# Last scan batch of a state-space layer: both products of a step added on TensorE, an expert's gathers, one-hots and scatters in another order

**Trace summary.** How to read it: one execution, slowest core, us unless ns; L and a number is a source line. 1 busy time by engine, 2 the same in 40 slices (tenths; PEclk the granted TensorE clock), 3 DMA queues, 4 the chain that set the end, 5 groups by cost and what they waited for, 6 DMA issues and landing times.

```text
span 682.6 us, 12896 instructions
## 1 busy us (share of the span) xinstructions
PE 546.2 (80%) x3447; PEld 405.4 (59%) x3448; DVE 508.9 (75%) x1205; ACT 338.5 (50%) x809; POOL 455.8 (67%) x551
## 2 busy tenths in 40 slices
PE   3598987689899899989876789890376999999990
PEld 2433335457576667767554456580345779999990
DVE  7647678999999989999997652234766776666664
ACT  1755768656566746556722334320474654444430
POOL 3205693989999989998987687787125653555450
PEclk9999998999999999999998789986587989999995
DMA  7998000010000000000300433546961121222206
GB/s 239 188 299 255 0 6 0 1 62 1 1 1 0 0 0 0 0 0 0 124 0 12 120 87 126 163 131 205 336 222 36 49 62 49 55 55 61 54 25 184
DMA packets 55018, 54.84 MB, mean 80 GB/s; under 512 B 7743, under 2 KB 44182, under 8 KB 53952
## 3 DMA queue, kind: packets, MB, share of 16 engines
q1 hardware_dynamic: 49584, 42.57, 20.8%
q0 software_dynamic: 5392, 11.76, 6.5%
HBM read 34.24 MB, written 21.12 MB: 81 GB/s over the span
## 4 chain that ended last, share of the span: by engine, by line
PE 43%; DVE 26%; POOL 11%; issue 9%; ACT 6%; DMA 3%; DVEq 1%; SPq 0%; ACTq 0%; POOLq 0%
DVE arena L507 9%; PE bank L1401 6%; PE bank L1388 6%; POOL expert_rows L1910 6%; PE bank L1038 5%; PE bank L1040 4%; PE bank L1007 4%; POOL bd L1845 3%; DVE arena L470 2%; PE bank L1079 2%; PE bank L977 2%; PE bank L1243 1%; DVE bn L313 1%; DVE hbuf L684 1%; PE bank L1025 1%
## 5 line engine op out<-in xcount | busy, mean ns | idle before, releaser
L507 DVE TENSOR_TENSOR_SCAN arena<-bank,arena 128x256 f32<-128x256 f32 x256 | 160.9, 666 | 6.9 <-issue 5.1
L1857 POOL TENSOR_TENSOR arena<-arena 128x256 f32<-128x256 f32 x128 | 100.1, 785 | 28.8 <-DVE arena L470 23.7
L1535 ACT ACTIVATE arena<-delta,nega 128x256 f32<-128x256 f32 (+1 forms) x256 | 108.0, 499 | 8.8 <-DVE delta L428 7.0
L1038 PE MATMUL bank<-bd,xnw 128*128 128x258 f32 x256 | 85.0, 414 | 23.4 <-DVE arena L507 19.2
L1960 POOL DMA_INDIRECT pair_rows<-w1b,xnT x48 | 50.4, 1049 | 58.0 <-DVE w1b L766 50.1
L1007 PE MATMUL bank<-arena,ident 128*128 128x256 f32 x256 | 78.4, 390 | 9.9 <-POOL arena L1857 6.4
L470 DVE SCALAR_TENSOR_TENSOR arena<-arena,inva,bank 128x256 f32<-128x256 f32 x192 | 82.5, 455 | 0.1
L1836 POOL TENSOR_TENSOR bd<-cfs,btok 128x258 f32<-128x258 f32 x128 | 77.4, 625 | 0.0
L1040 PE MATMUL bank<-bd,xnw 128*128 128x256 f32 x256 | 77.2, 383 | 0.0
L1038 PEld LDWEIGHTS bank<-bd,xnw 128*128 128x128 f32 x256 | 43.1, 191 | 49.5 <-DVE arena L507 24.9
L1518 ACT ACTIVATE hbuf<-bank,inva 128x256 f32<-128x256 f32 x64 | 26.8, 470 | 76.3 <-PE bank L1025 76.1
(11 more groups left out here) (291 smaller groups left out, 1082.6 us busy)
## 6 DMA issues: line engine op xcount, KB each, us to landing
expert_rows<-bd SPq DMA_DIRECT2D x8, 1024.0 KB, 9.7
xnT<-expert_rows SPq DMA_DIRECT2D x4, 1024.0 KB, 4.9
bd<-in_w SPq DMA_DIRECT2D x4, 1024.0 KB, 13.2
arena<-in_w SPq DMA_DIRECT2D x4, 1024.0 KB, 14.2
slots_in<-bd POOLq DMA_DIRECT2D x1, 3120.0 KB, 23.1
xnT<-slots_in SPq DMA_DIRECT2D x48, 65.0 KB, 1.8
xnw<-expert_rows SPq DMA_DIRECT2D x3, 1024.0 KB, 6.3
bd<-in_w SPq DMA_DIRECT2D x8, 256.0 KB, 4.0
```

Of the source, the lines that this page charges most:

```text
L507: m = V.tensor_tensor_scan(zb[:, s % 8, r, :], dw_bank(par, s)[:, r * L:(r + 1) * L], abar[:, s % 8, r, :], 0.0, ALU.add, ALU.mult)
L1038: pe.matmul(o[:, :, 0:P + 1], xT[:, par, 0, h * P:(h + 1) * P], bd[:, par, 0, 2 * n2:2 * n2 + 2, :], start=True, stop=False, skip_group_ch ...
L1535: m = nc.scalar.activation(abar[:, s % 8, r, :], delta[:, h, bass.ds(b * L, L)], ACT.Exp, scale=negs[:, h, n:n + 1])
L1857: nc.gpsimd.tensor_tensor(zb[:, s % 8, 0, :], zb[:, s % 8, 0, :], zb[:, s % 8, 1, :], ALU.add).then_inc(S["q_ready"], 1)
```

**Starting point.**

- median of 3 runs: 685.23 us (685.01 to 686.56)
- the profiled execution, its own time: 684.48 us
- its span, first to last instruction: 682.6 us
- busy in the span: PE, DVE, ACT, POOL: 546.2, 508.9, 338.5, 455.8 us
- mean granted TensorE clock: 0.939

**Reference program.**

```python
# the scans: state of 16 components for each of 256 channels, H = A_bar*H + U along 256 tokens
def step(H, inp):
    Ab_t, U_t, C_t = inp
    H = Ab_t * H + U_t
    y_t = jnp.einsum('bn,bdn->bd', C_t, H)
    return (H, y_t)
# the experts: each of 8 picks its 512 best of the 2048 tokens
scores = softmax(xt @ Wr)
G, idx = top_k(scores.T, 512)
h = gelu(einsum('ekd,edh->ekh', xt[idx], W1) + b1)
X_e = einsum('ekh,ehd->ekd', h, W2) + b2
out = zeros((2048, 128)).at[idx].add(G[..., None] * X_e)
```

**Patch.** In the last batch, from step 4 on, POOL no longer adds the two products. It still multiplies the second row where n2 is odd, and doesn't wait for the products where n2 is even. PE's new `y_both(s)` adds both rows into Y with two matmuls in place of the one of `y_sum`, and waits for DVE's products (`p_ready`) and, where n2 is odd, POOL's (`z_ready`).

POOL issues the four gathers of expert 0 in steps 5, 7, 8 and 9, those of expert 1 in steps 11, 12, 13 and 15. In the kernel before, those of expert 1 came behind the batch. DVE makes three one-hots in the batch (steps 1, 2, 7 instead of two in steps 1 and 3) and three lists (steps 5, 6, 11 instead of two in steps 9 and 13); PE compacts in steps 4, 5, 9 instead of 4 and 10. The one-hot of expert 3 takes the place that expert 2's had behind the batch, and its buffer; expert 2's goes to the buffer of expert 0. POOL's scatters come two experts later in its order: gather(2), ..., gather(6), put(0), gather(7), put(1), put(2), ..., put(7).

```diff
-                    if last and s in (1, 3):
-                        one_hot(s // 2)
-                    if last and s in (9, 13):
-                        indices(s // 10)
+                    if last and s in (1, 2, 7):
+                        one_hot((1, 2, 7).index(s))
+                    if last and s in (5, 6, 11):
+                        indices((5, 6, 11).index(s))
...
-            one_hot(2)
+            one_hot(3)
...
-            for e in range(AHEAD, E0):
+            for e in range(3, E0):
                 indices(e)
...
+            def y_both(s):
+                n2, h = s // 2, s % 2
+                pe.wait_ge(S["p_ready"], 7 * 16 + s + 3)
+                if n2 % 2:
+                    pe.wait_ge(S["z_ready"], 7 * 8 + 2 * (s // 4) + s % 2 + 1)
+                for r in range(2):
+                    m = pe.matmul(Y[:, h * L:(h + 1) * L], ident[:, :], zb[:, s % 8, r, :], start=False, stop=(s == 15 and r == 1),
+                                  skip_group_check=True)
+                m.then_inc(S["p_free"], 1)
...
-                    if s >= YLAG:
+                    if not more and s - YLAG >= Y_BOTH:
+                        y_both(s - YLAG)
+                    elif s >= YLAG:
                         y_sum(b, s - YLAG)
...
-                    if not more and s in (4, 10):
-                        compact(s // 10)
+                    if not more and s in (4, 5, 9):
+                        compact((4, 5, 9).index(s))
...
             for s in range(16 - YLAG, 16):
-                y_sum(7, s)
+                y_both(s)
...
             turn_rows(0)
-            compact(2)
+            compact(3)
             up0(0)
-            compact(3)
+            compact(4)
             turn_rows(1)
-            compact(4)
+            compact(5)
             up0(1)
-            compact(5)
+            compact(6)
             pe.wait_ge(S["dve_done"], 7)
             down0(0)
-            compact(6)
+            compact(7)
             turn_rows(2)
-            compact(7)
...
-                    pool.wait_ge(S["p_ready"], b * 16 + s + 3)
+                    both = not more and s >= 4
+                    if s // 2 % 2 or not both:
+                        pool.wait_ge(S["p_ready"], b * 16 + s + 3)
...
-                    elif s >= 12:
-                        gather(0, s - 12)
+                    elif s in (5, 7, 8, 9, 11, 12, 13, 15):
+                        k = (5, 7, 8, 9, 11, 12, 13, 15).index(s)
+                        gather(k // 4, k % 4)
...
-            for q in range(4):
-                gather(1, q)
...
-                if e > 3:
-                    put(e - 4)
-            for e in range(E0 - 4, E0):
+                if e > 5:
+                    put(e - 6)
+            for e in range(E0 - 6, E0):
                 put(e)
```

More of the change, by code:

```diff
@@ L177, in layer_pair @@
         hot = [f[:, o:o + NT * P // 2].bitcast(BF16).rearrange("p (t r) -> p t r", t=NT) for f, o in
-               [(xnT, 0), (xnT, NT * P // 2)] + [(arena, NT * P // 2 * k) for k in range(E0 - 2)]]
+               [(xnT, 0), (xnT, NT * P // 2), (xnT, 0)] + [(arena, NT * P // 2 * k) for k in range(1, E0 - 2)]]
         w1e = [w1b[:, e % 2, :] if e % 6 < 2 else bdf[:, 1024 * e - 2048:1024 * e - 1536] for e in range(E0)]
@@ L999, in down @@
                 m.then_inc(S["dn_ready"], 1)
+            Y_BOTH = 4
             def y_sum(b, s):
@@ L1855, in main @@
                                                 ).then_inc(S["z_ready"], 1)
-                        pool.wait_ge(S["z_ready"], b * 8 + 2 * (s // 4) + s % 2 + 1)
-                    nc.gpsimd.tensor_tensor(zb[:, s % 8, 0, :], zb[:, s % 8, 0, :], zb[:, s % 8, 1, :], ALU.add
-                                            ).then_inc(S["q_ready"], 1)
+                        if not both:
+                            pool.wait_ge(S["z_ready"], b * 8 + 2 * (s // 4) + s % 2 + 1)
+                    if not both:
+                        nc.gpsimd.tensor_tensor(zb[:, s % 8, 0, :], zb[:, s % 8, 0, :], zb[:, s % 8, 1, :], ALU.add
+                                                ).then_inc(S["q_ready"], 1)
                     if more:
```

**Estimate beforehand.** No engine is always busy; the expert stage was taken as bound by POOL's DMA count times their spacing. Terms -5.0 - 1.5 - 0.4 - 0.6 + 0.4 = -7.1 us, from 685.23 to 678.1 us; range 675.6 to 681.2.

**After the run.** Change in run time: -1.2%.

The changed kernel takes 677.24 us (median of 5 executions, 675.68 to 682.82), the kernel before beside it 686.56 us (685.01 to 688.87). The ratio is 0.9877, 95% interval 0.9853 to 0.9902: 8.4 us faster (6.7 to 10.1). In a second series of 7 executions it was 676.92 us against 686.85, ratio 0.9851 (0.9826 to 0.9876), that is 10.2 us (8.5 to 12.0). The ratio is estimated from all the executions and is not the quotient of the two medians, which are 9.3 and 9.9 us apart. The forecast was 7.1 us and 678.1 us, from a median of before of 685.23 us; here the kernel before had 686.56 and 686.85.

The account below looks back on a forecast made before the run.

Parts of the forecast that it names:

- A: Expert stage: expert 2's four gathers run before the first list, leaving 52 DMAs on POOL's chain; -5.0 us.
- B: Expert stage: four one-hots instead of five lie beside POOL's chain and lengthen gathers; -1.5 us.
- C: Last batch: longer in front by a one-hot and a list, tail 3.0 us instead of 6.1; -0.4 us net.
- D: Between last sum and first list: busier PE may keep 2.4 GHz for projection and transposes; -0.6 us (0 to -1.6).
- E: Last batch: PE's doubled sums cost nothing, 1.9 us a step against DVE's 1.79, with 2 us of cover.
- F: Expert stage: scatters two experts later, free while each scaled expert is ready; +0.4 us (0 to 2).
- three signs of its being wrong: DVE waits for PE in steps 8 to 15; line 1910 waits for DVE; the 52 DMAs take over 84 us.
- (1): Expert stage: slower landings make scatters of experts 4 to 7 wait, +2 to +4 us, 681.2 us; chance 0.13.
- (2): Last batch: a half-clock stretch puts PE behind over two steps, +1.5 us, 679.6 us; chance 0.10.
- (3): Last batch: PE stays at 1.2 GHz from step 9 to 15, net +4, 689 us; chance 0.04.
- (4): Expert 2's gathers are held and end 3 us past the first list, 681.1 us; chance 0.04.
- (5): Clock stays full to the list and the batch's tail is at its short end: -9.3, 675.9 us; chance 0.07.

Follow-up runs that it names:

- first profile: Profile of the changed kernel's slowest execution in its first series, 682.82 us; that series had median 677.24 us, ratio 0.9877.
- third profile: The changed kernel unaltered, profiled once more for its TensorE clock: one execution, 674.15 us.
- The experiment that shortens the wait: Changed kernel with expert 1's compaction one step later on PE and its list two steps later on DVE: 677.5 us, ratio 0.9867.
- four unused matmuls: Changed kernel plus four matmuls nobody reads, two behind the last sum and two behind the last projection: 677.64 us, ratio 0.9873.
- second profile: The changed kernel unaltered, run again as the yardstick: median 676.92 us, ratio 0.9851.
- expert 2 held: Changed kernel, but POOL issues expert 2's gathers only when expert 3's list is there: 684.36 us, ratio 0.9966.
- row sums late: Changed kernel with each DVE row sum behind the scaling of a later expert, row_sum(e - 3) behind gated(e): 676.66 us, ratio 0.9869.

**Why the prediction was right.**

Term by term, from the first profile of the changed kernel; the third profile is named where it differs.

- **A, -5.0:** 52 DMAs, spacing 1.25 and 1.27, expert 2's gathers in the idle time. Held back they cost 6.9 us of chain, 1.8 of which are slower scatters beside row sums.
- **B, -1.5:** the long gathers beside one-hots took 2.26, 2.87, 2.94 and 2.47 us, 6.8 more than four of 0.94; the five of before (2.26, 2.90, 2.90, 2.38 and 2.50 us) 8.2 more. That is -1.5, read from the rows; no run has this part alone. The one at 393.61 ends at 396.48, 0.83 us behind the one-hot that began at 393.37; the other three end 0.81 or 0.82 behind theirs. The Trainium skill (SBUF — State Buffer, two separate sides) says of another DVE instruction, a `tensor_copy`, that it blocks a DMA issued by GpSimd until about 115 ns past its end. The trace shows such DMAs held up by the one-hot too; when the block ended it doesn't show, only when the DMA instruction did.
- **C, -0.4:** the batch is 3.00 us longer (2.7 forecast), the tail 3.10 shorter (3.1 forecast): -0.1. The way to it was as told: two products of POOL in 1.86 us, which alone take 0.73 each, beside line 479.
- **D, -0.6:** this is the term that was mis-sized. It is +0.1 in two profiles and -2.4 in the third. I put the full clock at -1.6 because DVE's additions behind the transposes seemed to take as long as ever. At half clock they were waiting for PE each time (the first profile has 1.39, 0.17, 0.17 and 0.16 us before them, the kernel before 1.79, 0.17 and 0.17), and at full clock four of them run in 2.48 us with one wait of 0.39 ahead. And I took a mean of two states where each execution has one.
- **E, nothing:** DVE didn't wait for PE in the last batch, though PE's margin was thinner than the 2 us I wrote: the input of step 14 is ready at 371.48 us and scanned from 372.84, 1.36 us later. I had seen that compact(1) waits for the first list, but not that PE stands for 5.03 us there, nor that it is at half clock from 347.7 to 357.9 us; it then ran without idle from 354 us to the end of the tail. The experiment that shortens the wait shows that the wait cost nothing in the tail. The third profile has the half clock at other places, from about 340.1 to 346.9 and from 350.3 to 353.7 us, with the same batch and tail (37.99 and 2.99 us), and in neither does DVE wait for PE in the batch, so the half clock cost nothing there either.
- **F, +0.4:** one wait of 1.06 us, 0.76 over the usual gap, ahead of expert 4's first scatter. With it the chain is 7.08 us shorter, where A, B and F make 6.1; the rest is mostly the scatters beside row sums, which took 13.58 us and in the trace of before 14.77. I had written that these cost the same as before.

The prediction named three signs of its being wrong. DVE waiting for PE in steps 8 to 15 did not come, and the 52 DMAs took 83.3, 83.4 and 83.7 us in the three profiles, just under the 84 named. The third did come: the scatters of line 1910 (1926 in the changed kernel) wait for DVE in all three profiles. F had a price that covers it, so the sum stands, but by its own words this part of the picture was wrong: POOL does wait once for a scaled expert.

The sum was -7.1 and the stage of the first profile gives -7.13, with the clock low to the list. That they meet so closely is partly luck: the chain gave 1.0 us more than its terms, C and D together 1.0 less, and the stages of the three profiles have -7.1, -6.2 and -9.0. The ratios gave 8.4 and 10.2 us: the third profile, with the clock full, has -9.0 in the same stage, 2.4 of it from D. Whether the executions behind the median mostly had the full clock can't be seen without their profiles, but of the eleven profiles of kernels with the changed tail eight had 7.35 to 7.64 us to the list and three 9.54 to 10.07 (five and three without the four unused matmuls), which points that way. The eight are of executions of 674.15 to 681.18 us, the three of 682.60 to 690.53, and of the twelve executions in the two series only three took more than 682 us. The kernel before has one profile, with half clock in this place; how often it has the full clock there isn't known, so the price of D in the medians is not shown.

Of the rivals, (1), the ring, showed as the 0.76 us above; taking the row sum out of it changed nothing. (2) and (3) needed PE to hold DVE up; PE was at half clock in the batch, from 347.7 to 357.9 us, but the doubled sums began only when it was back (363.10), and DVE went on. (4) did not happen: 4.27 us of idle, or 1.84 at full clock, were left. (5) is what the full clock gives: -9.3 forecast, -9.0 in the third profile. I gave it 0.07, too little: the medians (677.24 and 676.92) lie between its 675.9 and the forecast's 678.1.

**What to carry to other kernels.**

Where a chain of DMAs issued by GpSimd bounds a stage, count the DMAs behind the last thing that releases it, and issue ahead what fits in the idle time before that; what fits depends on the shorter of the idle times the executions show, here 1.84 us and not 4.27. Making room on an engine (adding on PE) and using the room (gathers on POOL) gained 2.6 and 4.0 us alone and 8 to 10 together, so an undone part prices the interaction too. A term that depends on the clock is two cases with a price each, not a mean.

**What the runs showed that I had not expected.**

- The TensorE clock differs between executions of one kernel in stretches with the same work. From 100 to 150 us the mean granted clock was 0.83 in the changed kernel's second profile and 0.97 in its third, and the first one-hot came at 339.35 and 335.52 us.
- A row sum beside a scatter costs what the moment makes of it: 1.9 to 3.1 us for a DMA of 0.97. The six of them took 13.6, 13.7 and 13.6 us in the changed kernel's three profiles, 14.8 before, 15.4 with expert 2 held and 17.3 with the row sums late, differences larger than the smaller edits here were meant to gain.
- A gather beside a one-hot ends at a fixed distance behind it, wherever it begins: in the profile of before and the three of the changed kernel, 21 gathers that began 0.16 to 1.21 us behind a one-hot's start all ended 0.80 to 0.83 us behind its end. So what it loses depends on when it starts: 2.0 us at 0.17, 0.95 at 1.21.
- The granted clock fell in the changed kernel at about 381.8 us, some 2.2 us behind the end of a stretch, from 353.75 to 379.61 us, in which PE had been busy without idle. In the third profile PE's last sum ended at the same distance behind line 479's start (2.88 us, here 2.87), and the clock stayed full.
